# Edge MLP stage: two first layers share a PSUM bank and one ScalarE operation, x3 kept in one table, node scaling split four and four

**Trace summary.** How to read it: one execution, slowest core, us unless ns; L and a number is a source line. 1 busy time by engine, 2 the same in 40 slices (tenths; PEclk the granted TensorE clock), 3 DMA queues, 4 the chain that set the end, 5 groups by cost and what they waited for, 6 DMA issues and landing times. The chain is left out here.

```text
span 3199.3 us, 49066 instructions
## 1 busy us (share of the span) xinstructions
PE 2146.3 (67%) x10561; PEld 1506.3 (47%) x10561; DVE 2131.1 (67%) x8721; ACT 1683.0 (53%) x4589; POOL 1606.1 (50%) x1491
## 2 busy tenths in 40 slices
PE   3673435637776678888835777877867777773665
PEld 1232422525544566666632333433436666662554
DVE  5698423318886888898857777777735444441999
ACT  2493101218883555665637888898945444440222
POOL 3200467340007888888827655565517777774000
PEclk9896767769995866766767999999988787886999
DMA  2397422439997777887747999999966555542998
GB/s 68 102 371 306 89 37 70 119 49 326 325 323 259 235 239 239 247 250 244 231 99 216 296 286 283 293 293 283 273 181 194 183 179 183 184 150 92 310 317 287
DMA packets 494680, 696.61 MB, mean 218 GB/s; under 512 B 66364, under 2 KB 357399, under 8 KB 485933
## 3 DMA queue, kind: packets, MB, share of 16 engines
q1 hardware_dynamic: 416414, 511.30, 50.6%
q0 software_dynamic: 63360, 130.75, 15.3%
q10 hardware_dynamic: 14736, 52.96, 4.4%
HBM read 394.91 MB, written 327.18 MB: 226 GB/s over the span
## 5 line engine op out<-in xcount | busy, mean ns | idle before, releaser
L262 POOL DMA_INDIRECT xs<-x_d,table_src x400 | 386.2, 966 | 356.7 <-DVE x L1486 127.5
L262 POOL DMA_INDIRECT xs<-n_d,srcI x200 | 243.5, 1217 | 323.2 <-DVEq L1135 267.6
L262 POOL DMA_INDIRECT xd<-n_d,dstI x200 | 229.6, 1148 | 60.9 <-issue 54.2
L262 POOL DMA_INDIRECT xd<-x_d,table_dst x200 | 211.9, 1060 | 65.1 <-issue 65.1
L1700 POOL DMA_INDIRECT r_d<-rd,out_row x200 | 196.8, 984 | 61.4 <-issue 59.3
L1641 PE MATMUL bank<-nmsg,same 128*128 128x128 f32 x400 | 98.9, 330 | 135.8 <-ACT sums L1573 77.8
L1823 PE MATMUL bank<-xs,same 128*128 128x129 f32 x400 | 105.9, 354 | 124.8 <-DVE same L1765 67.4
L459 POOL DMA_INDIRECT sum_d<-add,to x40 | 64.4, 1609 | 248.5 <-ACT add L648 235.1
L1641 PEld LDWEIGHTS bank<-nmsg,same 128*128 128x128 f32 x400 | 60.5, 191 | 272.7 <-ACT sums L1573 214.2
L238 DVE RECIPROCAL rs<-root 128x4 f32<-128x4 f32 (+3 forms) x253 | 52.0, 206 | 190.6 <-ACT root L257 177.5
L257 ACT ACTIVATE root<-tmp,eps 128x4 f32<-128x4 f32 (+3 forms) x253 | 76.7, 303 | 187.4 <-DVE tmp L233 187.2
(11 more groups left out here) (382 smaller groups left out, 7192.1 us busy)
## 6 DMA issues: line engine op xcount, KB each, us to landing
n_d<-T SPq DMA_DIRECT2D x98, 528.0 KB, 3.9
nt<-n_d SPq DMA_DIRECT2D x49, 1056.0 KB, 7.3
r<-r_d SPq DMA_DIRECT2D x98, 520.0 KB, 5.7
bc<-dst_d SPq DMA_DIRECT2D x170, 256.0 KB, 4.7
r_d<-nv SPq DMA_DIRECT2D x49, 528.0 KB, 7.9
v_d<-nv SPq DMA_DIRECT2D x49, 528.0 KB, 7.8
nv<-v_d SPq DMA_DIRECT2D x49, 528.0 KB, 4.2
x_d<-x SPq DMA_DIRECT2D x100, 256.0 KB, 4.3
```

The costliest lines, as they stand in the source:

```text
L262: pool.indirect_dma_start(out=out, out_offset=None, in_=table, in_offset=bass.IndirectOffsetOnAxis(ap=index, axis=0)).then_inc(s, 16)
```

**Starting point.**

| what | value |
|---|---|
| time, median of 3 runs (lowest to highest) | 3204.6 us (3204.06 to 3209.49) |
| the profiled execution: its time; its span | 3201.05 us; 3199.3 us |
| PE, DVE, ACT, POOL busy over the span | 67%, 67%, 53%, 50% |
| MLP stage, 2000 to 2100 us: PE, DVE, ACT, POOL busy | 81.02, 76.81, 87.73, 61.49 us of 100 |
| the same stretch: granted TensorE clock, DMA share | 0.95, 0.97 |
| L1563 (ScalarE, `nhid`), 50 of them: first and last start | 1722.4 and 2366.7 us |
| L1580 (ScalarE scales node tiles), 245 of them | 99.6 us busy |
| scan step on TensorE: L1641 starts, L1642 follows, next part starts | 2001.49, 2001.81, 2002.13 us |
| store of node x3 to `x3_d`: size, us to landing | 512 KB, 4.9 |
| attention, 1500 to 1600 us: PE, DVE busy; DMA share | 81.67, 90.24 us of 100; 0.80 |
| layer-4 sums, 2600 to 2700 us: PE, POOL busy; DMA share | 77.92, 76.23 us of 100; 0.52 |
| GpSimd in layer-4 sums: one gather of 512 B rows, one scatter of 1040 B rows | 971 ns, 984 ns, 0.30 us between two |

**Computes.**

```python
# h = relu(layernorm(x)); this layer returns h + agg, and the outer line adds x
src_f, dst_f = h[src], h[dst]
hid = relu(concat([src_f, dst_f, edge_attr], 1) @ We1 + be1)          # 320 -> 32
msg = relu(hid @ We2 + be2)                                           # 32 -> 128
h2 = relu(concat([dst_f, msg], 1) @ Wn1 + bn1)                        # 256 -> 64
node_msg = relu(h2 @ Wn2 + bn2)                                       # 64 -> 128
agg = segment_sum(node_msg, dst, num_segments=N)
x3 = x + h + agg
# layer 4: h = relu(layernorm(x3)); gather h[src], weigh, sum by dst, @ W, batch norm, relu, + x3
```

**Patch.** The 32 columns of `We1a/b/c` move to columns 64 to 95, with zeros in columns 0 to 63. `hidden(g)` so starts rows 0 to 95 of one of two banks, and `nhidden(g-1)` adds the 64 node rows of the group before into rows 0 to 63 of the same bank. One ScalarE operation on 96 rows replaces two. TensorE's and ScalarE's orders change with it. One of eight node tiles moves from ScalarE to VectorE (`BD` 3 to 4). `x3_d` goes: x3 is in `r_d` only, the layer-4 gathers read whole rows of 260 from it into `xs`, the relu writes a new tile `h`, and the attention stage clears the unused columns of the edge rows of `r_d`.

```diff
@@ attention stage: new store, issued once a group
+                    def clear_v(g, s):
+                        sp.dma_start(r_d[bass.ds(g * (G * P) + NN, G * P), D:RW].rearrange("(j p) f -> p j f", p=P),
+                                     clear[:, :, :]).then_inc(cleared, 16)
...
-                    pipeline(sp, NGE, [(bc_used, 4), (load_bc, 0), (load_nodes, 0, -1), (first_used, 6), (load_first, 2), (store, 8),
+                    pipeline(sp, NGE, [(bc_used, 4), (load_bc, 0), (load_nodes, 0, -1), (first_used, 6), (load_first, 2), (clear_v, 2), (store, 8),
@@ edge MLP stage
-            B, BD, late = 2 * G, 3, 1
+            B, BD, late = 2 * G, 4, 1
...
-                        sp.dma_start(rows_of(x3_d, g, D, NN), x3[:, s % 4, :, :]).then_inc(stored[s % 4], 16)
+                        sp.dma_start(rows_of(r_d, g, D, NN), x3[:, s % 4, :, :]).then_inc(stored[s % 4], 16)
...
                     def store_x3(g, s):
                         sp.wait_ge(nx_ready, g + 1)
-                        sp.dma_start(chunk_of(x3_d, g, 0, D), nx[:, s % 4, :, :]).then_inc(nx_stored[s % 4], 16)
                         sp.dma_start(chunk_of(r_d, g, 0, D), nx[:, s % 4, :, :]).then_inc(nx_stored[s % 4], 16)
@@ ScalarE
                     def hidden(g, s):
-                        act.wait_ge(hid_ps, g + 1)
-                        nc.scalar.activation(hid[:, s % 2, :], hid_p[0:32, :], ACT.Relu, bias=C["be1"][0:32, :]).then_inc(hid_in, 1)
+                        if isinstance(g, int) and g == NGE:
+                            act.wait_ge(nhid_ps, NGE)
+                            rows = slice(0, 64)
+                        else:
+                            act.wait_ge(hid_ps, g + 1)
+                            if not (isinstance(g, int) and g == 0):
+                                act.wait_ge(nhid_ps, g)
+                            rows = slice(0, 96)
+                        nc.scalar.activation(hid[rows, s % 2, :], hid_p[s % 2][rows, :], ACT.Relu, bias=C["b1"][rows, :]).then_inc(hid_in, 1)
...
-                    def nhidden(g, s):
-                        act.wait_ge(nhid_ps, g + 1)
-                        nc.scalar.activation(nhid[0:64, s % 2, :], nhid_p[0:64, :], ACT.Relu, bias=C["bn1"][0:64, :]).then_inc(nhid_in, 1)
...
-                    pipeline(act, NGE, [(hsT_copy, 4), (total(0), 6), (nodes_h2, 2, -1), (nhidden, 5), (total(1), 6), (hidden, 4),
+                    pipeline(act, NGE, [(hsT_copy, 4), (total(0), 6), (nodes_h2, 2, -1), (total(1), 6), (hidden, 4, 1),
                                         (total(2), 6), (relus, 2), (nmessage, 5), (message, 4), (total(3), 6), (nodes_v, 2 + late, -1),
@@ TensorE
-                        nc.tensor.matmul(msg_p[:, :], W["We2"][0:32, :], hid[:, s % 2, :], start=True, stop=True).then_inc(msg_ps, 1)
+                        nc.tensor.matmul(msg_p[:, :], W["We2"][64:96, :], hid[64:96, s % 2, :], start=True, stop=True).then_inc(msg_ps, 1)
...
                     def nhidden(g, s):
-                        nc.tensor.matmul(nhid_p[0:64, :], W["Wn1a"][:, 0:64], hdT[:, s % 2, :], start=True, stop=False)
+                        alone = isinstance(g, int) and g == NGE - 1
+                        out = hid_p[(s + 1) % 2][0:64, :]
+                        nc.tensor.matmul(out, W["Wn1a"][:, 0:64], hdT[:, s % 2, :], start=alone, stop=False, skip_group_check=True)
                         pe.wait_ge(msg_in, g + 1)
-                        nc.tensor.matmul(nhid_p[0:64, :], W["Wn1b"][:, 0:64], msg[:, s % 2, :], start=False,
-                                         stop=True).then_inc(nhid_ps, 1)
+                        nc.tensor.matmul(out, W["Wn1b"][:, 0:64], msg[:, s % 2, :], start=False, stop=True,
+                                         skip_group_check=True).then_inc(nhid_ps, 1)
...
-                        pe.wait_ge(nhid_in, g + 1)
...
+                        pe.wait_ge(hid_in, g + 2)
...
-                    pipeline(pe, NGE, [(total(0), 6), (nhidden, 5), (total(1), 6), (hidden, 4), (total(2), 6),
-                                       (nmessage, 5), (message, 4), (total(3), 6), (transposes, 3)], S8)
+                    pipeline(pe, NGE, [(total(0), 6), (hidden, 4), (total(1), 6), (nhidden, 5), (total(2), 6),
+                                       (transposes, 3), (nmessage, 5), (total(3), 6), (message, 4)], S8)
@@ layer-4 sums
-                            gather(pool, xs[:, s, j, 0:D], x3_d, table_src[:, edges:edges + 1], src_in[s])
+                            gather(pool, xs[:, s, j, :], r_d, table_src[:, edges:edges + 1], src_in[s])
...
-                            nc.scalar.activation(xs[:, s, j, 0:D], xs[:, s, j, 0:D], ACT.Relu, bias=nb[:, s, j:j + 1],
+                            nc.scalar.activation(h[:, s % 4, j, 0:D], xs[:, s, j, 0:D], ACT.Relu, bias=nb[:, s, j:j + 1],
```

More of the change, by code:

```diff
@@ L140, in build @@
         x2_d = dram("x2_d", (NN + EP, D))
-        x3_d = dram("x3_d", (NN + EP, D))
         v_d = dram("v_d", (NN, TW))
@@ L189, in build @@
         R = {n: sb("r_" + n, [P, D]) for n in ("b1", "b2", "bo", "bvo", "gamma", "beta", "bgamma", "bbeta", "b3")}
-        C = {n: sb("c_" + n, [P, 1]) for n in ("be1", "be2", "bn1", "bqk", "bv")}
+        C = {n: sb("c_" + n, [P, 1]) for n in ("b1", "be2", "bqk", "bv")}
         wb = sb("wb", [2, D])
@@ L350, in build @@
                      (W["W1"][:, :], t["L0_gnn_W1"]), (W["W2"][:, :], t["L0_gnn_W2"]), (W["W3"][:, :], t["L3_gnn_W"]),
-                     (W["We1a"][:, 0:32], t["L2_gnn_We1"][0:D, :]), (W["We1b"][:, 0:32], t["L2_gnn_We1"][D:2 * D, :]),
-                     (W["We1c"][0:64, 0:32], t["L2_gnn_We1"][2 * D:2 * D + 64, :]), (W["We2"][0:32, :], t["L2_gnn_We2"]),
+                     (W["We1a"][:, 64:96], t["L2_gnn_We1"][0:D, :]), (W["We1b"][:, 64:96], t["L2_gnn_We1"][D:2 * D, :]),
+                     (W["We1c"][0:64, 64:96], t["L2_gnn_We1"][2 * D:2 * D + 64, :]), (W["We2"][64:96, :], t["L2_gnn_We2"]),
                      (W["Wn1a"][:, 0:64], t["L2_gnn_Wn1"][0:D, :]), (W["Wn1b"][:, 0:64], t["L2_gnn_Wn1"][D:2 * D, :]),
                      (W["Wn2"][0:64, :], t["L2_gnn_Wn2"]),
-                     (W["Wn2"][64:65, :], t["L2_gnn_bn2"].rearrange("(a n) -> a n", a=1)),
-                     (C["be1"][0:32, :], as_col(t["L2_gnn_be1"])), (C["be2"][:, :], as_col(t["L2_gnn_be2"])),
-                     (C["bn1"][0:64, :], as_col(t["L2_gnn_bn1"])), (C["bqk"][:, :], as_col(t["L1_gnn_bqk"])),
+                     (W["Wn2"][96:97, :], t["L2_gnn_bn2"].rearrange("(a n) -> a n", a=1)),
+                     (C["b1"][64:96, :], as_col(t["L2_gnn_be1"])), (C["be2"][:, :], as_col(t["L2_gnn_be2"])),
+                     (C["b1"][0:64, :], as_col(t["L2_gnn_bn1"])), (C["bqk"][:, :], as_col(t["L1_gnn_bqk"])),
                      (C["bv"][:, :], as_col(t["L1_gnn_bv"])),
@@ L1041, in build @@
             x2 = sb("x2", [P, 4, G, D], F32, c)
+            clear = sb("clear", [P, G, TW], F32, c)
+            cleared = sem("at_cleared")
             B, late = 2 * G, 5
@@ L1112, in load_first @@
                         load_carry(sp, g, s).then_inc(first_in[s % 4], 16)
+                    sp.wait_ge(set_up, 1)
+                    def clear_v(g, s):
+                        sp.dma_start(r_d[bass.ds(g * (G * P) + NN, G * P), D:RW].rearrange("(j p) f -> p j f", p=P),
+                                     clear[:, :, :]).then_inc(cleared, 16)
                     def store(g, s):
@@ L1123, in store_nodes @@
                         sp.dma_start(chunk_of(x2_d, g, D), nt[:, s % 4, :, 0:D]).then_inc(n_stored[s % 4], 16)
-                    pipeline(sp, NGE, [(bc_used, 4), (load_bc, 0), (load_nodes, 0, -1), (first_used, 6), (load_first, 2), (store, 8),
+                    pipeline(sp, NGE, [(bc_used, 4), (load_bc, 0), (load_nodes, 0, -1), (first_used, 6), (load_first, 2), (clear_v, 2), (store, 8),
                                        (store_nodes, 3, -1)], S8)
+                    sp.wait_ge(cleared, 16 * NGE)
                     for s in range(4):
@@ L1132, in _ @@
                     nc.vector.memset(st[:, :, :, :], 0.0)
+                    nc.vector.memset(clear[:, :, :], 0.0)
                     nc.vector.memset(sums[:, 3, G - 1, :], 0.0).then_inc(sum_in, 1)
@@ L1343, in build @@
             hsT, hdT = (sb(n, [P, 2, G * P], F32, c) for n in ("hsT", "hdT"))
-            hid = sb("hid", [32, 2, G * P], F32, c)
             msg = sb("msg", [P, 2, G * P], F32, c)
-            nhid = sb("nhid", [65, 2, G * P], F32, c)
+            hid = sb("hid", [97, 2, G * P], F32, c)
             nmsg = sb("nmsg", [P, 2, G, D], F32, c)
@@ L1357, in build @@
             summed, scaled, h_ready, hT_ps, hsT_in, hdT_in, hid_ps, hid_in, msg_ps, msg_in, \
-                nhid_ps, nhid_in, nmsg_ps, nmsg_in, same_ready, sum_ps, sum_in, set_up, r_link, x3_ready = (
+                nhid_ps, nmsg_ps, nmsg_in, same_ready, sum_ps, sum_in, set_up, r_link, x3_ready = (
                     sem(f"mlp_{n}") for n in (
```

(47 more changed lines are left out.)

**Forecast.** The MLP stage was taken to decide, by ScalarE's in-order step: 5.44 + 9.23 = 14.67 us, 1.5 us more over 50 steps, +76 us; DMA perhaps -10, clearing stores perhaps +3. Forecast 3272 us, range 3225 to 3298.

**After the run.** Change in run time: +5.5%.

| | before | after |
|---|---|---|
| time, median (lowest to highest) | 3206.1 us (3191.05 to 3212.31), 8 runs | 3381.93 us (3372.07 to 3388.22), 8 runs |
| ratio | | 1.0548, 95% interval 1.0526 to 1.057: slower |
| attention, first gather to the first gather of the MLP stage | 962.3 to 1665.0: 702.7 us | 964.6 to 1673.1: 708.5 us |
| MLP stage, to the first gather of the layer-4 sums | 1665.0 to 2385.7: 720.7 us | 1673.1 to 2576.5: 903.4 us |
| from there to the end | 813.6 us | 812.9 us |

What follows compares the result with a forecast made beforehand.

Steps and rivals of the forecast that it cites:

- What ScalarE saves: MLP stage, ScalarE's step: `nhid` operation 0.57 us and one node tile 0.41 us go, 0.98 us if the order allowed it.
- That the order takes more than it gives: MLP stage: edge layer, scan pair, node layer after `hsT` copy 5.44 us, plus unshrunk 9.23 us: 14.67 us a step, +76 us.
- The step that failed: MLP stage, TensorE's edge layer after the `hsT` copy: taken as 2.87 us, part of the 5.44 us.
- The gift of the relieved DMA: MLP stage: DMA loses 512 KB of about 3.8 MB a step, which gives back some stalls, perhaps -10 us.
- Layer-4 sums with whole rows of 1040 B: Layer-4 sums: paced by GpSimd, indirect DMA 971 ns with 512 B rows, 984 ns with 1040 B: no change.
- The clearing stores in the attention stage: Attention stage: 50 clearing stores fall into it, with its DMA share of 0.80, perhaps +3 us.
- The strongest way to the other side: MLP stage: joint operation fed early enough, ScalarE's 0.98 us times 50 comes off, 3156 us; chance of faster 0.12.

**Why the prediction had the direction and missed the time.**

Predicted was 3272 us (3225 to 3298), slower with a chance of 0.83; measured were 3382 us. Main cause of the outcome: the joint ScalarE operation, with the engine orders that belong to it, makes TensorE's edge layer (the first matmuls on the edges), a scan pair (two small matmuls of the running sum) and the node layer follow the `hsT` copy one after the other. TensorE idles for 3.05 us ahead of them, and behind that gap the edge layer runs mostly at half the clock. With everything in but the joint operation and its orders the kernel took 3190 us, so these cost 191 us. Filling the gap with matmuls that nobody reads took 101 us of that away (3281 us), although the fillers themselves cost about 17 us: that is the clock. The other 91 us are those 17 us and the order. That TensorE's transposes also moved ahead of its node message was not tried by itself; they were still there in the runs that brought 165 and 202 us back.

- What ScalarE saves. Forecast was 0.98 us a step: the node operation 0.57, one node tile 0.41. Right as work: with the order mended, steps of 12.20 us appeared where 13.1 to 13.2 us stood before. The mean came down less, to 13.00 us from 13.27 us.
- That the order takes more than it gives. Forecast was a row of 5.44 us behind the `hsT` copy, plus 9.23 us until the next copy is done, 14.67 us a step. Right as a mechanism and near in size for full clock: with the gap filled most steps took 14.55 us, and the mean was 14.78 us with the steps in which the fillers came late. In the changed kernel ScalarE waits 3.26 us at the second scan step and 1.64 us at the joint operation; with the gap filled it waited 0.86 and 1.64 us. Moving the `hsT` copy ahead of `nodes_v` (ScalarE's making of the layer-4 node rows) and the `hdT` copy to the end of VectorE's step before brought 165 us back with the joint bank kept.
- The step that failed: "the edge layer (2002.13 to 2005.00, 2.87 us)", taken over from the kernel before as if its clock came with it. It took 5.33 us, 2.46 us more (4.7 to 5.6 us in the other steps), since the new order has TensorE idle for 3.05 us just ahead of it and the granted clock is 0.50 in most of it. The mean step so became 16.94 us, not 14.67: 2.3 us times 50 are 114 us, close to what the fillers regained, 101 us, or 118 us without their own cost. The prediction noted that TensorE did the node layer during `nodes_v` before and no longer would, and did not ask what that idle time does to the clock. The trace of the kernel before had the answer: in the second step of its MLP stage TensorE waited 3.85 us, and the same three pairs then took 4.45 us at a granted clock of 0.62 (1719.80 to 1724.25 us).

```profile
1719.80 1.38 PE L1609 MATMUL bank<-hsT,w_We1a 128*32 128x512 f32 x2 [3.85 <-ACT hsT L1551]
1720.96 1.91 PE L1611 MATMUL bank<-hdT,w_We1b 128*32 128x512 f32 x2
1722.81 1.51 PE L1613 MATMUL bank<-efT,w_We1c 64*32 64x512 f32 x2
```

- The gift of the relieved DMA, forecast as perhaps 10 us: DMA share fell from 0.97 to 0.70. The store is gone, and part of the fall is the longer step. With the one table and the node split alone the kernel gained 12 us in all; how much of that is the DMA's was not told apart.
- Layer-4 sums with whole rows of 1040 B: no change forecast, none seen (813.6 and 812.9 us from their first gather to the end; a gather took 971 ns before and 969 ns after). DMA share rose from 0.52 to 0.62 there and cost nothing.
- The clearing stores in the attention stage: 3 us forecast, and the stage was 5.8 us longer in the changed kernel's profile (708.5 against 702.7 us). The other four profiled kernels have the same stores and took 700.7, 703.2, 699.2 and 703.8 us for the stage, so no cost of the stores is seen.
- The strongest way to the other side, 3156 us by an early enough joint operation: not the case as written, but with the two copies and VectorE's mask of equal rows made earlier the same joint operation gave 3180 us.

In the changed kernel's profile the granted clock is 0.50 to 0.62 over the edge layer in 49 of 50 steps and back at 1.00 before the step is over, with a mean of 0.78 between 1800 and 2200 us where 0.97 stood before. The Trainium skill, "TensorE: Matmul & The Clock Gate", section "HAM oscillation — how this bites in real kernels", tells of a loop in which a wait ahead of every tile sends the engine back to the lower clock on every tile; by that, this trace agrees, with ScalarE's `hsT` copy in the place of the loop's transfer. The price of such a step could be worked out beforehand: 2.87 us of matmuls at half the clock take about 2.9 us more, and 2.46 us more were measured.

**What to carry to other kernels.**

Joining two operations of different groups ties their producers together: before it is done, list for each engine what lies between the last thing it gets and the first thing it owes, and see whether another engine's long part (here `nodes_v`, 3.2 us) still overlaps it. Where a new order opens a gap of some 3 us in TensorE's work, price the matmuls behind it at half the clock, and if they feed the engine that sets the step, count that in full. When an order is mended, look for the next late producer at once: a shorter step takes slack from all engines, and here steps of 12.2 and about 15.3 us that took turns were its sign.

**What was not expected of the hardware.**

- Extra matmuls made the kernel faster: with three unread 512-column matmuls a step the granted clock rose from 0.78 to 0.96 between 1800 and 2200 us and the time fell from 3382 to 3281 us.
- The gap that costs the clock can be short. After 3.05 and 3.19 us it was 0.50 in what followed; after one gap of 1.39 us it was 0.52 in the 3.45 us behind it, while another gap of 1.39 us left it at 1.00. In the changed kernel a gap of 1.39 us and 0.7 us of small matmuls stand ahead of the long gap in every step; in one step the clock was 0.50 throughout the long gap (2100.53 to 2103.51 us), so it had fallen before that gap, while in the step before it was still 1.00 between 2082.00 and 2083.00 us, inside a gap that ran from 2081.86 to 2084.91 us. So the length of the last gap alone doesn't say whether or when the clock falls.
- The two levels that the stretches show, 1.00 and 0.50, with values between only where a stretch spans a change, are those that the Trainium skill's "TensorE: Matmul & The Clock Gate", section "Part 1: The HAM clock gate (the "warmup" mystery)", names as full and half rate, 2.4 and 1.2 GHz.
- An indirect gather occupied GpSimd for 969 ns with rows of 1040 B and for 971 ns with rows of 512 B.
